# A graph layer and a routed feed-forward layer on one core: order of adds, router and first statistics

**Profiler page.** How to read it: one execution, slowest core, us unless ns; L and a number is a source line. 1 busy time by engine, 2 the same in 40 slices (tenths; PEclk the granted TensorE clock), 3 DMA queues, 4 the chain that set the end, 5 groups by cost and what they waited for, 6 DMA issues and landing times.

```text
span 801.9 us, 22611 instructions
## 1 busy us (share of the span) xinstructions
PE 718.7 (90%) x6559; PEld 619.7 (77%) x6561; DVE 537.8 (67%) x1946; ACT 415.3 (52%) x1007; POOL 403.7 (50%) x419
## 2 busy tenths in 40 slices
PE   4986455999999999999999999999999999999972
PEld 3875334788887887888788888888888888888962
DVE  4678896778777877687886656556565655656542
ACT  3767793566675766677524434343443434444431
POOL 2267342766676667566665534343443434343332
PEclk9998767899999999999999999999999999999997
DMA  8983152365554656354465555453535445353431
GB/s 283 373 323 109 65 134 74 119 125 128 149 134 96 134 127 140 85 109 102 82 122 129 112 93 75 62 80 57 81 55 78 67 66 75 57 77 56 66 48 20
DMA packets 146562, 87.52 MB, mean 109 GB/s; under 512 B 97585, under 2 KB 138162, under 8 KB 146482
## 3 DMA queue, kind: packets, MB, share of 16 engines
q1 hardware_dynamic: 120306, 50.54, 26.5%
q0 software_dynamic: 26176, 35.94, 24.4%
HBM read 21.88 MB, written 46.47 MB: 85 GB/s over the span
## 4 chain that ended last, share of the span: by engine, by line
DMA 25%; issue 16%; PE 11%; DVE 10%; POOL 4%; ACT 1%; POOLq 1%; DVEq 0%; ACTq 0%
DMA out_dram<-y,target 25%; PE bank L1416 6%; DVE y L1150 5%; POOL out_dram L562 3%; PE bank L1387 3%; PE bank L1288 1%; POOL routed L548 1%; DVE shared L1117 1%; DVE shared L1131 1%; PE bank L1271 1%; PE bank L1320 0%; ACT rows_t L666 0%; DVE stats L832 0%; POOL rows L520 0%; DVE h L851 0%
## 5 line engine op out<-in xcount | busy, mean ns | idle before, releaser
L1416 PE MATMUL bank<-xt,weights 128*128 128x256 f16 (+1 forms) x3408 | 383.1, 271 | 11.1 <-DVE weights L971 9.9
L1416 PEld LDWEIGHTS bank<-xt,weights 128*128 x3408 | 327.5, 98 | 54.3 <-issue 13.1
L562 POOL DMA_INDIRECT out_dram<-y,target x138 | 215.9, 1565 | 270.6 <-DVE y L1150 233.1
L637 ACT ACTIVATE silu<-bank,silu_scale 128x256 f32<-128x256 f32 (+1 forms) x284 | 131.9, 465 | 172.3 <-PE bank L1416 127.7
L1387 PE MATMUL bank<-weights,shared 128*128 x1656 | 192.9, 273 | 4.8 <-DVE shared L1117 1.8
L1387 PEld LDWEIGHTS bank<-weights,shared 128*128 128x128 f16 x1656 | 160.3, 98 | 27.6 <-issue 8.5
L627 ACT CAST shared<-shared 128x256 f16<-128x256 f32 (+1 forms) x284 | 111.8, 394 | 114.9 <-DVE shared L1131 114.6
L548 POOL DMA_INDIRECT routed<-rows,slot_index x128 | 128.4, 1003 | 57.5 <-issue 56.9
L1131 DVE SCALAR_TENSOR_TENSOR shared<-bank,up_scale,silu 128x256 f32<-128x256 f32 (+1 forms) x284 | 129.6, 473 | 22.4 <-ACT silu L637 20.2
L1117 DVE TENSOR_TENSOR shared<-shared 128x256 f16<-128x256 f32 (+1 forms) x284 | 132.9, 468 | 15.7 <-ACT shared L627 3.4
L1110 DVE CAST target<-staged 128x2 uint32<-128x2 int32 (+1 forms) x71 | 12.0, 169 | 136.0 <-DMA out_dram<-y,target 135.9
(11 more groups left out here) (166 smaller groups left out, 542.9 us busy)
## 6 DMA issues: line engine op xcount, KB each, us to landing
weights<-in_L_ffn_W_dram SPq DMA_DIRECT2D x24, 512.0 KB, 9.4
out_dram<-h SPq DMA_DIRECT2D x16, 512.0 KB, 3.7
xg<-in_x_dram SPq DMA_DIRECT2D x14, 512.0 KB, 5.3
out_dram<-y,target POOLq DMA_INDIRECT x138
routed<-pad_rows SPq DMA_DIRECT2D x8, 264.0 KB, 3.1
routed<-rows,slot_index POOLq DMA_INDIRECT x128, 2.5
xt<-routed SPq DMA_TRANSPOSE x71
xr<-routed SPq DMA_DIRECT2D x67, 8.0 KB
```

Source lines behind the costliest of these rows:

```text
L562: pool.indirect_dma_start(out, bass.IndirectOffsetOnAxis(ap=target[:, par, c:c + 1], axis=0), y[:, par, c, :], None, compute_op=ALU.add).t ...
L637: nc.scalar.activation(silu[:, hc % 2, 0:width(i)], bank[hc][:, 0:width(i)], ACT.Silu, scale=silu_scale[:, 0:1]).then_inc(silu_ready, 1)
L1416: mm = nc.tensor.matmul(bank[hc][:, side * TILE:side * TILE + width(i)], halves[:, bass.ds(w + ((2 * side + a) * PIECE + k * HID + hc * P) ...
```

**Timings so far.**

| what | before |
|---|---|
| median of 3 runs | 806.77 us (805.9 to 807.79) |
| the profiled execution's own time | 803.7 us |
| its span in the profile | 801.9 us |
| TensorE matmuls busy | 718.7 us, 90% of the span |
| VectorE busy | 537.8 us, 67% |
| ScalarE busy | 415.3 us, 52% |
| GpSimd busy | 403.7 us, 50% |
| chain of waits, share of DMA | 25%, all of it the adds to the output |

**Computes.**

```python
# x: (64, 128, 256), adj: (128, 128), W: (256, 256), Wg: (256, 8), W1, W3: (8, 256, 512), W2: (8, 512, 256)
s = rsqrt(adj.sum(axis=1))
x = x + (adj * s[:, None] * s[None, :]) @ (layernorm(x) @ W) + bias
t = layernorm(x).reshape(-1, 256)
top_vals, top_idx = top_k(t @ Wg + bg, 2)
g = zeros(T, 8) with softmax(top_vals) at top_idx
y = sum over experts e of g[:, e] * ((silu(t @ W1[e]) * (t @ W3[e])) @ W2[e])
out = x + y
```

**Change tried.** Six things are moved. (1) From step 6 on, the transposed rows go to PSUM banks 2 and 3 and not 0 and 1, and TensorE transposes them once all four groups of the first tile have been taken; the router comes behind the first up group of the second tile and not directly behind the transposes. (2) The product that gives the places of the tokens goes ahead of the last up group, not of the third, and VectorE takes the places there too. (3) In each step GpSimd issues the adds of the two tiles of the step before, behind the low parts and ahead of the scatter; before, it issued one late tile's add there and the step's first tile's add behind the scatter. (4) VectorE copies a tile's target rows just ahead of scaling that tile's y, not one tile earlier. (5) Reading a tile's staged rows therefore waits for the targets two tiles back. (6) At the beginning VectorE computes the first group's statistics ahead of the squares of the router's weights, and TensorE sums these behind the first two products.

```diff
@@ -342,7 +342,7 @@
 
         def turn_bank(n, half):
 
-            return bank[LEAD_TURN[half] if n < LEAD else half]
+            return bank[LEAD_TURN[half] if n < LEAD else 2 + half]
 
         def scattered_rows(engine, groups):
 
@@ -569,14 +569,13 @@
                     if is_first(n, LEAD + 2):
                         scatter(n - 2, par)
                     else:
-
-                        i, tile_par = early(n, par, 0)
-                        add(i - 1, 1 - tile_par)
+                        add(*early(n - 1, 1 - par, 0))
+                        add(*early(n - 1, 1 - par, 1))
                     scatter(n - 1, 1 - par, range(G) if n + 1 < NG else [0, 1])
-                    add(*early(n, par, 0))
                     return
                 if kind == "end":
                     low_parts(n - 1, 1 - par)
+                    add(*early(n - 1, 1 - par, 0))
                     add(*early(n - 1, 1 - par, 1))
                     scatter(n - 2, par, [2, 3])
                     add(*early(n, par, 0))
@@ -814,9 +813,6 @@
                 link(nc.vector.tensor_tensor(bias_row[:, j + 1, :], bias_row[:, j, :], bias_cut[:, j, :],
                                              ALU.subtract))
             nc.vector.tensor_copy(bias_cut[:, 2, :], bias_row[:, 2, :]).then_inc(bias_cut_ready, 1)
-            dve.wait_ge(router_loaded, 32)
-            nc.vector.tensor_tensor(wg_squares[:, :, :], wg_sb[:, :, :], wg_sb[:, :, :], ALU.mult
-                                    ).then_inc(wg_squared, 1)
             dve.wait_ge(adj_turned, 1)
             nc.vector.tensor_scalar(adj_t[:, :], bank[TURN][:, 0:P], degree[:, 1:2], None, ALU.mult
                                     ).then_inc(setup_ready, 1)
@@ -1094,6 +1090,9 @@
 
                 dve.wait_ge(rows_loaded[par], (i - par) * 8 + 16)
                 c = slice(0, parts(i))
+                if not is_first(i, 2):
+
+                    dve.wait_ge(target_ready, i - 1)
                 nc.vector.tensor_copy(staged[:, par, c], xr[:, par, c, TOKEN - D].bitcast(I32)).then_inc(staged_ready, 1)
                 nc.vector.tensor_scalar(own[:, par, c], xr[:, par, c, FIRST - D], tile_expert[:, bass.ds(i, 1)], 2.0,
                                         ALU.is_equal, ALU.mult).then_inc(own_ready, 1)
@@ -1109,7 +1108,7 @@
                     dve.wait_ge(y_added, adds_before(i - 1))
                 nc.vector.tensor_copy(target[:, par, 0:parts(i)], staged[:, par, 0:parts(i)]).then_inc(target_ready, 1)
 
-            def tile(i, par, midway=lambda: None, before_y=lambda: None):
+            def tile(i, par, late=lambda: None, before_y=lambda: None):
 
                 def low(hc):
                     dve.wait_ge(hid_high, i * HC + hc + 1)
@@ -1122,8 +1121,8 @@
 
                     if hc == 1 and is_last(i):
                         scale_y(i - 1, 1 - par)
-                    if hc == 2:
-                        midway()
+                    if hc == HC - 1:
+                        late()
                     dve.wait_ge(silu_ready, i * HC + hc + 1)
                     if not is_first(i):
 
@@ -1134,7 +1133,6 @@
                     if hc >= 1:
                         low(hc - 1)
                 low(HC - 1)
-                take_target(i, par)
                 before_y()
                 if not is_first(i) and not is_last(i):
                     scale_y(i - 1, 1 - par)
@@ -1144,6 +1142,7 @@
 
             def scale_y(i, par):
 
+                take_target(i, par)
                 dve.wait_ge(gate_ready, i + 1)
                 dve.wait_ge(down_ready, i + 1)
                 for c in range(parts(i)):
@@ -1155,6 +1154,9 @@
             dve.wait_ge(consts_ready, 1)
             statistics1(0, 0)
             inverse(0, 0, std1_ready, norm1_ready)
+            dve.wait_ge(router_loaded, 32)
+            nc.vector.tensor_tensor(wg_squares[:, :, :], wg_sb[:, :, :], wg_sb[:, :, :], ALU.mult
+                                    ).then_inc(wg_squared, 1)
 
             def take_diagonal():
 
@@ -1218,7 +1220,7 @@
                 if kind == "end":
                     tile(*early(n, par, 0), before_y=lambda: take_rows(n - 1))
                     route(n - 1, 1 - par)
-                    tile(*early(n, par, 1), midway=lambda: places(n - 1, 1 - par))
+                    tile(*early(n, par, 1), late=lambda: places(n - 1, 1 - par))
                 elif kind == "tiles":
                     first_of_kind = is_first(n, LEAD + 2)
                     if first_of_kind:
@@ -1256,9 +1258,6 @@
             pe.wait_ge(consts_ready, 1)
             pe.wait_ge(adj_half, 1)
             nc.tensor.transpose(bank[TURN][:, 0:P], adj_sb[:, :], ident32[:, :]).then_inc(adj_turned, 1)
-            pe.wait_ge(wg_squared, 1)
-            nc.tensor.matmul(bank[ROUTER][:, 0:KC * E], ones[:, :], wg_squares[:, :, :].rearrange("p c e -> p (c e)"),
-                             start=True, stop=True).then_inc(wg_summed, 1)
 
             pe.wait_ge(setup_ready, 1)
 
@@ -1390,7 +1389,7 @@
                                                   stop=(hc == HC - 1 and j == len(terms) - 1))
                 mm.then_inc(down_ready, 1)
 
-            def tile(i, par, w=None, h1_taken=None, midway=lambda: None):
+            def tile(i, par, w=None, h1_taken=None, ahead_of={}):
 
 
                 if is_last(i):
@@ -1405,8 +1404,8 @@
                     if not is_first(i):
 
                         pe.wait_ge(hid_ready, (i - 1) * HC + hc + 1)
-                    if hc == 2:
-                        midway()
+                    if hc in ahead_of:
+                        ahead_of[hc]()
                     if hc == 2 and h1_taken is not None:
 
                         pe.wait_ge(h1_done, h1_taken)
@@ -1423,8 +1422,6 @@
 
             def finish(n, par):
 
-                turn_rows(n, par, 0)
-                turn_rows(n, par, 1)
                 router(n, 0)
                 router(n, 1)
 
@@ -1448,9 +1445,11 @@
                     tile(a, a_par)
                     w = weights_of(b)
 
-                    pe.wait_ge(hid_ready, a * HC + 2)
-                    finish(n - 1, 1 - par)
-                    tile(b, b_par, w, midway=lambda: picks_before(n - 1, 1 - par))
+                    pe.wait_ge(hid_ready, (a + 1) * HC)
+                    turn_rows(n - 1, 1 - par, 0)
+                    turn_rows(n - 1, 1 - par, 1)
+                    tile(b, b_par, w, ahead_of={1: lambda: finish(n - 1, 1 - par),
+                                                HC - 1: lambda: picks_before(n - 1, 1 - par)})
                     counts(NG, len(ENDS) + 1)
                 elif kind == "tiles":
                     a, a_par = early(n, par, 0)
@@ -1507,6 +1508,9 @@
 
             z(0, 0, 0)
             z(0, 0, 1)
+            pe.wait_ge(wg_squared, 1)
+            nc.tensor.matmul(bank[ROUTER][:, 0:KC * E], ones[:, :], wg_squares[:, :, :].rearrange("p c e -> p (c e)"),
+                             start=True, stop=True).then_inc(wg_summed, 1)
             phase1_steps(step, lambda: None, lambda times: counts(COUNTED[times], times + 1))
 
             tiles_after(pe, tile, {MID - 1: lambda: pe.wait_ge(tiles_ready, len(ENDS) + 1)})
```

**Estimate beforehand.** TensorE was taken to set the interleaved steps' pace, with GpSimd limiting the gain; 2 us there, 4 to 5 us in the last tiles and 1.5 to 2 us at the beginning made about 8 us: 799 us, between 794 and 805.

**Effect.** Run time went down by 1.6%.

| what | before | after |
|---|---|---|
| median | 807.28 us (805.9 to 811.01, 4 runs) | 794.77 us (792.57 to 798.25, 4 runs) |
| ratio | | 0.9844, 95% interval 0.9813 to 0.9875 |
| profiled execution | 803.7 us, span 801.9 us | 798.25 us, span 796.5 us |
| first product of layer one | 11.97 us | 9.88 us |
| first up product of a tile | 128.76 us | 133.35 us |

What follows compares the result with a forecast made beforehand.

Steps and rivals of the forecast that it cites:

- 2 us in the interleaved steps: Ten steps interleaving layer one with expert tiles: covering TensorE's wait gains at most 6 us, limited by GpSimd to 2 us.
- 4 to 5 us in the last tiles: Last five or six tiles: y is ready ahead of the landing, only the adds' own chain remains; 4 to 5 us.
- 1.5 to 2 us at the beginning: Beginning: VectorE's 2.32 us wait for the router's bias no longer precedes the first statistics; 1.5 to 2 us gained.
- two thirds of TensorE's gain: Interleaved steps: of at most 6 us from covering TensorE's wait, GpSimd's step leaves 2 us.
- forecast step of about 25 us: GpSimd's interleaved step after the change: about 25 us, against 25.3 us before and 24.7 us that TensorE would need.
- 3.5 us for waiting between two adds: GpSimd's interleaved step: the second add waits for the first to land, 3.5 us beyond issue already counted.
- The losing case: Interleaved steps: GpSimd's step grows to 26.7 us, ten steps lose 14 us, the rest gives 6 back; 815 us, slower 0.12.
- the late landing: Interleaved steps: the first of GpSimd's two adds lands late among the scatters, growing its step to 26.7 us.
- the forecast's path: Last tiles: add, landing, y, next add; 0.2 us from landing to y, then 1.8 us to GpSimd's issue.

**Why the forecast of 799 us held, and where its terms were off.**

The forecast was 799 us, within 794 to 805, faster; measured were 794.77 us. Direction and time held, but of the three terms of its sum (2 us in the interleaved steps, 4 to 5 us in the last tiles, 1.5 to 2 us at the beginning) only the middle one came near what was timed. That the total landed in the range is partly luck: the interleaved steps gave several times what was counted, and the beginning took time where it was to give some.

The main cause of the 12.5 us is the router's move together with the new order of GpSimd's adds. Each of the two alone is worth nothing or less: with the later target copy already in, the new order of adds left the time at 803.2 us, the router's move made it 815.2 us, and both together made it 791.6 us. Between the runs with the target copy in, the two together are worth 11.5 us. TensorE had waited 0.66 us in each step for the copy of the transposed rows; an up group now covers that, and the step falls from 25.3 to 24.6 us. By the traces the steps account for some 6 us of the 11.5. The rest lies in the step of the first tiles (38.0 us with the target copy alone, 34.7 us with the two on top of it) and in step 13 (29.3 and 27.2 us), where TensorE's granted clock was higher as well (0.92 for 0.85 from 130 to 165 us, 1.00 for 0.95 from 290 to 325 us); what part of that the change itself brings is not shown. The move also makes the places of the tokens come one up group later. In the old order GpSimd stands in front of the scatter at that moment, waits 2.2 us and starts it 0.83 us after the places are written; its step becomes 26.6 us and TensorE waits for the low parts. In the new order GpSimd spends the same time on two adds and the landing between them, and the places have been there for 2.3 us when it starts the scatter.

Point by point:

- That TensorE sets the pace with GpSimd close behind was right. That GpSimd would give away two thirds of TensorE's gain was too careful: its forecast step of about 25 us was 24.4 to 24.8 us in most steps, and that was enough for TensorE's 24.6. A few tenths of a microsecond in that estimate decided over ten steps; and by the forecast's own figures (21.4 us of work and 3.5 us for waiting between two adds, so 24.9 us in place of 25.3) ten steps would have been worth 4 us, not the 2 us that it counted. In the two traces the steps from 7 to 16 gave 5.1 us and the step of the first tiles 2.4 us more. The latter is not the change's alone, since with nothing but the new beginning that step was already 1.8 us shorter (36.0 us against 37.9).
- What the forecast did not see is the late places. It treated the new order of adds as a risk to the router's gain, while the runs show it to be the condition for it. The losing case that it named, GpSimd's step at 26.7 us and 815 us in all, is what happens without the new order: 26.6 us and 815.2 us, though by the wait for the places and not by the late landing that it had named.
- At the end, the forecast had y ready ahead of the add's landing and 4 to 5 us saved. The mechanism is as forecast: between landing and next issue 0.75 us are left of about 2 us, and copying the target rows later, alone, made the kernel 5.3 us faster (interval 3.3 to 7.0 us, from 0.9913 to 0.9959 of 808.4 us). One trace shows 2.8 us of that between the first half tile and the last add; where the rest lies stays open. The last two adds went from landing to issue in 0.75 us before the change too, so the forecast's path covers only the adds ahead of them.
- At the beginning the sign was wrong. The first product came 2.1 us earlier, close to the 1.5 to 2 us that were counted, but that part alone made the kernel 1.5 us slower (ratio 1.0019, 1.0003 to 1.0035), and the change without it was 3.2 us faster than the whole, though those two were timed apart, each against the kernel before (0.9787, 0.9767 to 0.9807, and 0.9844, 0.9813 to 0.9875). The failed step is that an earlier start reaches the end. In the traces of the kernel before, of the whole change and of all six of its parts, VectorE adds the third group's residual between 41.25 and 42.85 us, whatever the start was, because it needs the store of the first group's rows to have landed. That store is issued at 30.6 to 32.2 us behind the loads of the experts' weights, and the DMA engines are full from 24 to 48 us (a share of 1.07 or 1.08 at 369 to 382 GB/s). Starting early turns into waiting: 2.3 and 2.7 us with the new beginning, 0.35 to 1.64 us in five of the six traces without it (2.6 us in the sixth, so this wait also varies by itself).
- Why the new beginning costs time, and does not just gain nothing, is not settled. The granted clock is one candidate. Over whole executions it was 0.957 to 0.963 in all four of the whole change and 0.966 to 0.970 in all five of the change without its new beginning, which were faster; in every recorded execution of the other kernels it was 0.953 to 0.964, so a low clock is not the new beginning's mark either. Of the 5.1 us between these two traces, 3.0 us lie in step 13, far behind the beginning. At the beginning itself, the windows of the trace (core's time, busy TensorE, its weight loads, VectorE, ScalarE, GpSimd, then granted clock as a share of full speed, DMA share, GB/s) were, after:

```profile
36.00:48.00 12.00, 8.92 (x47) 6.61 (x48) 5.43 (x29) 4.25 (x12) 5.37 (x10) 0.78 1.07 381
```

and before:

```profile
36.00:48.00 12.00, 10.64 (x116) 9.13 (x117) 8.26 (x41) 7.36 (x19) 6.33 (x11) 1.00 1.07 380
```

The mean granted clock fell to 0.78 in the window in which TensorE waited 2.9 us for that residual; the layer's products took 540 ns there on average, 405 ns before. But the six traces without the new beginning had 0.86 or 1.00 in the same window, the latter once after a wait of 2.8 us, so neither the lower clock nor its tie to the wait is settled.

**What to carry to other kernels.**

Filling one engine's wait by moving its work shifts everything that hangs on that work; look up who stands waiting for it, and give that engine something else to do in the meantime, because neither half may be worth anything alone. An earlier start is only worth what the next shared resource lets through: before counting it, look for the first wait on a DMA that does not move with it. Where every buffer is used by two tiles in turn, copying an index buffer as late as its use allows can take a landing out of the chain.

**What the runs showed of the hardware.**

The low level of TensorE's granted clock cost more than the wait before it. In step 13, behind the building of a tile table on VectorE, TensorE waits 1.9 to 2.3 us for VectorE's residual, before the change and after it. With the whole change, this is what followed (the layer's first four products behind the wait; then windows of TensorE alone: core's time, busy TensorE, granted clock, DMA share, GB/s):

```profile
308.90 2.08 PE L1287 MATMUL bank<-gw_sb,zt 128*128 128x256 f32 x4
...
305.00:310.00 5.00, 2.92 (x13) 0.89 0.30 108
310.00:315.00 5.00, 5.00 (x17) 0.50 0.31 108
```

and with the change without its beginning, after 2.3 us of waiting:

```profile
307.47 1.13 PE L1290 MATMUL bank<-gw_sb,zt 128*128 128x256 f32 x4
...
305.00:310.00 5.00, 2.73 (x14) 1.00 0.30 108
310.00:315.00 5.00, 5.00 (x48) 1.00 0.71 200
```

In the first, the clock from 310 to 315 us was 0.50, which is the lower of the two levels (1.2 GHz of 2.4), in the second it was full. The counts of 17 and 48 do not compare, because the windows hold different products; like for like, the four products took 2.08 us in the one and 1.13 us in the other, and the 48 of the up product behind them 6.69 and 5.40 us. The step took 30.2 us in the one and 27.2 us in the other, so about the same wait (2.08 and 2.27 us) was once followed by a lower clock worth 3 us and once not. Of all eight traces, a clock below full followed this wait in five (steps of 29.3 to 30.2 us) and not in three (27.2 to 28.4 us). The Trainium skill, TensorE: Matmul & The Clock Gate, The HAM clock gate, says that this gate sets the clock to one of two levels, 1.2 and 2.4 GHz; the window at 0.50 agrees with the lower one, and 0.78 and 0.89 would be means over both.
